# Projections side by side, values on 128 rows, and a third attention in halves, in an eight-core block-of-layers kernel

### What is the reference?

```python
xn = layernorm(x)                                   # x: (2, 2048, 128)
out = x + nystrom_attention(xn) + ffn(xn)

# nystrom_attention, 16 heads of 8, 64 landmarks
attn3 = softmax(q_l @ k.T)                          # 64 x 2048 per head ("third attention")
out = softmax(q @ k_l.T) @ (pinv(softmax(q_l @ k_l.T)) @ (attn3 @ v))

# ffn: six layers, 16 heads of 64, windows of 32 tokens
for i in range(6):
    t = shift_tokens(x)
    q, k, v = split(t @ Wqkv[i])
    q, k = rotary(l2norm(q) * q_scale[i]), rotary(l2norm(k) * k_scale[i])
    attn = softmax(8 * q @ k_window.T + mask)       # each window sees itself and the one before: 32 x 64
    x = (attn @ v_window) @ Wo[i] + x
    x = gated_mlp(layernorm(shift_tokens(x))) + x   # as x = ... + x
```

### What does the change do?

In the third attention, scores, maximum and exponential go in halves of 1024 columns, with the first transposes of the pair before put between the two halves of the scores; the products write four blocks of 32 rows (two pairs of heads' values as weights, one block for each of four tiles of tokens), which are summed by the product with `pick` that was a transpose; ScalarE takes three of the four copies in place of two. In the main loop the order of the projections is v, k, q, one behind the other; the mask and its identity are fp32r and no longer bf16; the probabilities are stored by two copies of 64 rows into a buffer with zeros elsewhere, so that a product of values has 128 rows and 64 columns in place of two with 64 rows and 32 columns; the rotary sums are two whole operations on GpSimd in place of four on halves; the output weights come in one transfer; and the blocks of every engine stand in another order. The core of the diff:

```diff
-        identb = sb("identb", [P, P], bf16)
-        mask = sb("mask", [P, 2, UW], bf16)
+        identr = sb("identr", [P, P], part)
+        mask = sb("mask", [P, 2, UW], part)
...
-            for x in range(2):
-                for h in range(2):
-                    sp.dma_start(wo_sb[rows(x), h:HEADS // 2:2, :], wo[layer, rows(h), x:HEADS // 2:2, :]).then_inc(wo_in, 16)
+            sp.dma_start(wo_sb[:, :, :], wo[layer, :, :, :]).then_inc(wo_in, 16)
...
-                                after(dve, b_s, u.g)
-                                after(dve, b_e, u.g - 2)
-                                nc.vector.tensor_reduce(nmx[:, u.slot:u.slot + 1], s3, AX.X, ALU.max, negate=True).then_inc(b_max, 1)
+                                after(dve, b_max, u.g - 2)
+                                for h in range(2):
+                                    after(dve, b_s, 2 * u.g + h)
+                                    nc.vector.tensor_reduce(nm2[:, u.slot, h:h + 1], s3[h], AX.X, ALU.max, negate=True).then_inc(b_half, 1)
+                                after(dve, b_half, 2 * u.g + 1)
+                                after(dve, b_e, 2 * (u.g - 2) + 1)
+                                nc.vector.tensor_tensor(nmx[:, u.slot:u.slot + 1], nm2[:, u.slot, 0:1], nm2[:, u.slot, 1:2],
+                                                        ALU.min).then_inc(b_max, 1)
...
-                                for j in (2, 3):
-                                    copy_transposed(dve, nc.vector.tensor_copy, u.g, j)
...
+                                after(dve, b_tr, 4 * u.g + 3)
+                                after(dve, b_u, 4 * u.g + 1)
+                                nc.vector.tensor_copy(p3T[:, 1, :], bank[5][:, :]).then_inc(b_pT_dve, 1)
...
-                                for j in (0, 1):
-                                    copy_transposed(act, nc.scalar.copy, u.g, j)
+                                for j in range(3):
+                                    after(act, b_tr, 4 * u.g + j)
+                                    after(act, b_u, 4 * u.g + j - 2)
+                                    nc.scalar.copy(p3T[:, j % 2, :], bank[4 + j % 2][:, :]).then_inc(b_pT_act, 1)
...
-                                nc.scalar.activation(p3[:, u.slot, :], s3, ACT.Exp, bias=nmx[:, u.slot:u.slot + 1],
-                                                     accum_out=sum3[:, u.slot:u.slot + 1]).then_inc(b_e, 1)
+                                after(act, b_sum, u.g - 2)
+                                for h in range(2):
+                                    nc.scalar.activation(p3[:, u.slot, h * SEQ // 2:(h + 1) * SEQ // 2], s3[h], ACT.Exp,
+                                                         bias=nmx[:, u.slot:u.slot + 1],
+                                                         accum_out=sum3[:, u.slot, h:h + 1]).then_inc(b_e, 1)
...
                     def _(pe):
+                        def scores(u, half):
+
+                            after(pe, b_e, 2 * (u.g - 1) + half)
+                            q_hi, q_lo = (q[:, 2 * u.n:2 * u.n + 2, :].rearrange("p h m -> p (h m)") for q in (qlb_hi, qlb_lo))
+                            for c in (2 * half, 2 * half + 1):
+                                k = slice(c * CHUNK, (c + 1) * CHUNK)
+                                nc.tensor.matmul(bank[c][:, :], q_hi, kT_hi[:, k], start=True, stop=False)
+                                nc.tensor.matmul(bank[c][:, :], q_hi, kT_lo[:, k], start=False, stop=False)
+                                last = nc.tensor.matmul(bank[c][:, :], q_lo, kT_hi[:, k], start=False, stop=True)
+                            last.then_inc(b_s, 1)
...
+                        def products(u, j):
+                            if j < 3:
+                                after(pe, b_pT_act, 3 * u.g + j)
+                            else:
+                                after(pe, b_pT_dve, u.g)
+                            for i in range(4):
+                                last = nc.tensor.matmul(
+                                    bank[6][32 * i:32 * i + 32, 0:P], vt[:, 4 * j + i, u.n // 2 * 32:u.n // 2 * 32 + 32],
+                                    p3T[:, j % 2, i * P:(i + 1) * P], start=(j == 0), stop=(j == 3))
+                            last.then_inc(b_u, 1)
...
-                                last.then_inc(b_s, 1)
+                                scores(u, 0)
+                            u = at(1)
+                            if u:
+                                transposes(u, 0)
+                                transposes(u, 1)
+                            u = at(0)
+                            if u:
+                                scores(u, 1)
...
-                                def products(j):
-                                    after(pe, b_pT[j // 2], 2 * u.g + j % 2)
-                                    for i in range(4):
-                                        n = 4 * j + i
-                                        last = nc.tensor.matmul(
-                                            bank[6][0:2 * NDH, 0:P], vt[:, n, u.n * 2 * NDH:(u.n + 1) * 2 * NDH],
-                                            p3T[:, j % 2, i * P:(i + 1) * P], start=(n == 0), stop=(n == BT - 1))
-                                    last.then_inc(b_u, 1)
-
-                                transposes(0)
-                                transposes(1)
-                                products(0)
-                                transposes(2)
-                                products(1)
-                                transposes(3)
-                                products(2)
-                                products(3)
+                                products(u, 0)
+                                transposes(u, 2)
+                                products(u, 1)
+                                transposes(u, 3)
+                                products(u, 2)
+                                products(u, 3)
...
-            pT = buf("pT", [P, 2, 4, P])
+            pT = buf("pT", [P, 2, 4, 4, 2, WIN])
...
-                            for k, used in enumerate((q_used, k_used)):
-                                after(pool, used, u.g)
-                                for hf in range(2):
-                                    dst = rc[:, u.half, k, :, hf * HALF:(hf + 1) * HALF]
-                                    last = nc.gpsimd.tensor_tensor(dst, dst, rs[:, u.half, k, :, (1 - hf) * HALF:(2 - hf) * HALF], ALU.add)
-                            last.then_inc(rot_ready, 1)
+                            after(pool, k_used, u.g)
+                            whole = rc[:, u.half, 1, :, :, :].rearrange("p h f d -> p (h f d)")
+                            nc.gpsimd.tensor_tensor(whole, whole, rs[:, u.half, 1, :, :, :].rearrange("p h f d -> p (h f d)"), ALU.add)\
+                                .then_inc(rot_k, 1)
+                        u = at(0)
+                        if u:
+
+                            after(pool, q_used, u.g)
+                            whole = rc[:, u.half, 0, :, :, :].rearrange("p h f d -> p (h f d)")
+                            nc.gpsimd.tensor_tensor(whole, whole, rs[:, u.half, 0, :, :, :].rearrange("p h f d -> p (h f d)"), ALU.add)\
+                                .then_inc(rot_q, 1)
...
+                            after(act, pT_mm, u.g)
+                            after(act, av_mm, u.g - 2)
+
+                            for x in range(2):
+                                last = nc.scalar.copy(pT[rows(x), u.half, :, :, x, :], bX[rows(x), :].rearrange("p (i j q) -> p i j q", i=4, j=4))
+                            last.then_inc(pT_ready, 1)
...
+                        def rotate(u, k, source, ready, normed, done):
+
+                            by_head = source.rearrange("p (h f d) -> p h f d", f=2, d=HALF)
+                            dve.wait_ge(f_tab, 4 * (u.layer + 1))
+
+                            after(dve, ready, u.g)
+                            after(dve, normed, u.g - 2)
+                            for out, i in ((rc[:, u.half, k, :, :, :], 2 * k), (rs[:, u.half, k, :, ::-1, :], 2 * k + 1)):
+                                last = nc.vector.tensor_tensor(out, by_head,
+                                                               tab[:, u.layer % 2, i, u.t:u.t + 1, :].rearrange("p t (f d) -> p t f d", f=2)
+                                                               .broadcast_to([P, UH, 2, HALF]), ALU.mult)
+                            last.then_inc(done, 1)
...
-                            nc.tensor.matmul(bS[:, :], identb[:, :], mask[:, 0 if u.t == HALO_TILES else 1, :], start=True, stop=True)
+                            nc.tensor.matmul(bS[:, :], identr[:, :], mask[:, 0 if u.t == HALO_TILES else 1, :], start=True, stop=True)
...
-                            if u.half == 0:
-                                pe.wait_ge(w_low, pieces_done(u.layer))
-                                after(pe, xs_low, u.n)
-                            after(pe, v_raw, u.g - 1)
```

(100 more changed lines are left out.)

352 lines of the change are left out of this document (157 added, 195 removed).

### What does the profiler show before the change?

The page is one execution under the profiler, slowest core; times in us unless marked ns, Lnnn a source line. Parts: engine busy times, 40 slices in busy tenths (PEclk is TensorE's granted clock), DMA queues, the critical chain, the costliest instruction groups (busy, mean ns, idle before and its releaser), DMA issues. The chain is left out here.

```text
span 789.7 us, 30430 instructions; the slowest of 8 cores (784.0 to 789.7 us)
## 1 busy us (share of the span) xinstructions
PE 729.9 (92%) x12166; PEld 614.2 (78%) x12166; DVE 655.0 (83%) x1471; ACT 519.9 (66%) x1124; POOL 476.2 (60%) x580
## 2 busy tenths in 40 slices
PE   1789999967999999999999999999999999999994
PEld 0467768845888888888888888888888888888874
DVE  5744444569999999999999999999999999999873
ACT  1623333346677787777887788877877777777654
POOL 0400005278986777777777877787777866665210
PEclk9979999979999999999999999999999999999998
DMA  7400001024222334233342333333242322323100
GB/s 181 82 0 1 1 1 56 4 61 109 76 73 56 83 83 110 59 82 87 93 122 62 88 100 86 101 83 82 74 119 56 82 56 61 87 64 77 28 1 17
DMA packets 47164, 54.09 MB, mean 68 GB/s; under 512 B 13236, under 2 KB 25522, under 8 KB 47026
## 3 DMA queue, kind: packets, MB, share of 16 engines
q1 hardware_dynamic: 47026, 52.17, 25.8%
HBM read 19.31 MB, written 0.33 MB: 25 GB/s over the span
## 5 line engine op out<-in xcount | busy, mean ns | idle before, releaser
L913 POOL TENSOR_TENSOR rc<-rc,rs 128x256 f32<-128x256 f32 x248 | 174.0, 730 | 66.5 <-DVE rs L1126 66.5
L890 POOL TENSOR_TENSOR qkn<-rc,r 128x512 f32<-128x512 f32 x124 | 126.8, 1043 | 25.2 <-DVE r L1210 24.4
L1334 PEld LDWEIGHTS psum<-pT,v 64*64 64x64 f32 x3968 | 120.5, 135 | 9.0 <-issue 5.5
L1334 PE MATMUL psum<-pT,v 64*64 64x32 f32 x3968 | 127.4, 220 | 0.0
L1227 PE MATMUL psum<-wqkv_hi,xs_hi 128*128 128x512 f32 x186 | 87.3, 470 | 5.8 <-POOL xs_lo L920 2.4
L1126 DVE TENSOR_TENSOR rc<-psum,tab 128x512 f32<-128x512 f32 x124 | 84.6, 682 | 7.9 <-ACT sq L953 4.7
L926 POOL TENSOR_TENSOR e<-e,rden 128x512 f32<-128x512 f32 x62 | 65.0, 1049 | 41.2 <-DVE rden L1178 41.2
L1126 DVE TENSOR_TENSOR rs<-psum,tab 128x512 f32<-128x512 f32 x124 | 84.2, 679 | 0.0
L1166 DVE TENSOR_REDUCE ss<-sq 128x16 f32<-128x1024 f32 x62 | 74.9, 1208 | 0.0
L1228 PE MATMUL psum<-wqkv_lo,xs_hi 128*128 128x512 f32 x186 | 74.4, 400 | 0.0
L1229 PE MATMUL psum<-wqkv_hi,xs_lo 128*128 128x512 f32 x186 | 74.3, 400 | 0.0
(11 more groups left out here) (187 smaller groups left out, 1747.6 us busy)
## 6 DMA issues: line engine op xcount, KB each, us to landing
v<-vtok SPq DMA_DIRECT2D x186, 128.0 KB, 2.4
stage<-in_L_ffn_Wqkv SPq DMA_DIRECT2D x36, 256.0 KB, 2.9
v<-vtok SPq DMA_DIRECT2D x124, 64.0 KB, 2.1
wo_sb<-in_L_ffn_Wo SPq DMA_DIRECT2D x24, 128.0 KB, 3.1
w_sb<-in_L_ffn_W SPq DMA_DIRECT2D x6, 341.0 KB, 3.5
xtok<-in_hidden SPq DMA_DIRECT2D x2, 512.0 KB, 5.6
consts<-in_constants SPq DMA_DIRECT2D x1, 849.0 KB, 10.8
w_sb<-in_L_ffn_W SPq DMA_DIRECT2D x6, 128.0 KB
```

The costliest lines, as they stand in the source:

```text
L890: nc.gpsimd.tensor_tensor(qkn[:, k, :, :], rc[:, u.half, k, :, :], r[:, u.half, k * UH:(k + 1) * UH].unsqueeze(2).broadcast_to([P, UH, DH] ...
L913: last = nc.gpsimd.tensor_tensor(dst, dst, rs[:, u.half, k, :, (1 - hf) * HALF:(2 - hf) * HALF], ALU.add)
L1334: last = nc.tensor.matmul(by_head[rows(x), a, h, w, :], v2[rows(x), u.slot, w, u.half, a * 2 + h, :], pT[rows(x), u.half, a * 2 + w // 2, ...
```

### How long did it take before?

| | |
|---|---|
| time, median of 3 (range) | 791.71 us (790.93 to 793.13) |
| profiled execution: its own time, span of the profile | 792.53 us, 789.7 us |
| granted TensorE clock, cores | 0.981 to 0.990 |
| busy over the span: PE, DVE, ACT, POOL | 92%, 83%, 66%, 60% |
| DVE work of L1126 (rotary tables), four operations of 128x512 in a unit | 0.68 us each |
| POOL work of L913 (rotary sums), 248 of 128x256 | 174.0 us, 730 ns each |
| ACT copy of the probabilities from PSUM (L987), 128x512 | 595 ns each |

### What was expected?

The prediction took TensorE and VectorE together to hold the main loop, with nothing taken off VectorE. From 791.7 us it took 12 us for the loop and 15 us for the third attention: 765 us, between 744 and 786 us.

### Faster or slower?

The kernel now needs 2.7% more time.

The changed kernel takes 813.3 us (810.9 to 813.6, four runs) against 791.3 us: a ratio of 1.027, with a 95% interval of 1.024 to 1.029. It is slower, by 22 us.

What follows compares the result with a forecast made beforehand.

Steps and rivals of the forecast that it cites:

- fewer gaps by the new order: Main loop: with GpSimd's shorter sums and about 0.2 us from value products, put at 0.2 us a unit in all.
- 12 us gain in the loop: Main loop: 0.2 us saved on each of 62 units, 12 us off the kernel's time.
- The counter-case that it named: Main loop: new order and ScalarE's second copy make VectorE wait, 0.5 us a unit, 808 us; slower overall had chance 0.11.
- What bounds the loop: Main loop: TensorE and VectorE both nearly full; VectorE's work unchanged, so at most 0.4 us a unit, 25 us, is won.
- The product of values: Main loop: loads on 128 rows cost about 61 ns, 32 of them 1.95 us a unit, about 0.2 us saved.
- The third attention: Before the main loop: cheaper products bring a pair from 8.6 to 6.7 us, about 1.9 us for eight pairs, 15 us.
- column blocks run side by side: Third attention: read from query-key products at 17 ns each; in four blocks 32 records should cost about 1.3 us.

### Why was the prediction wrong?

The prediction was 765 us, from 744 to 786, with faster at 0.84. Measured were 813.3 us, against 791.3 us before.

**The main cause.** The order of the blocks is what made the kernel slower: with every part of the change kept and the old order of the main loop restored it took 749.1 us. About half of that loss is in the drain. The change puts the blocks of the first attention's five own tiles at the end of every step on each engine. There they form one serial round, TensorE's scores, VectorE's softmax, ScalarE's exponential, ScalarE's copy of the tile before, TensorE's products, with nothing of the last units left beside it. Steps of the drain, which had been 7.0 to 9.6 us long, grew to as much as 15.7 us, and the drain from 67.9 to 99.8 us. With these blocks alone put back the drain was 72.9 us and the kernel took 785.9 us in place of 813.3. A part of the 27 us is TensorE's clock: behind each wait the same 16 product records took 3.4 to 3.8 us at a granted clock of 0.50 to 0.57, where they had taken 2.0 to 2.1 us at 1.00; over the five steps that is 8 us. The page "PSUM — Partial Sum Buffer" of the Trainium skill, in "Engine vs sequencer instructions", calls the queues of ScalarE, VectorE and GpSimd strictly first in, first out; the trace agrees for ScalarE, as a copy whose source was ready at 769.0 us started at 771.1 us, behind an exponential that was ahead of it in the written order.

**The step that failed** is "fewer gaps by the new order", of which I made part of a 12 us gain in the loop, with nothing at all for the drain. In place of fewer gaps the order cost 27 us in the loop and 33 us in the drain, against a kernel with the same parts in the old order, which took 749.1 us. The prediction had looked only at stretches that were full and had not asked what a block's place does where the pipeline runs empty. The counter-case that it named (the new order and ScalarE's second copy of the probabilities make waits, 0.5 us a unit, 808 us) was right that the order makes waits, and by luck near in time: it placed the whole loss in the loop, which grew by only 7.6 us over the kernel before, and had nothing for the drain's 32 us. It blamed the copy in part, which did no harm: values on 128 rows with that copy, alone in the kernel before, made it 777.6 us.

**What bounds the loop** was read rightly for the old order. The prediction said that the change takes nothing off VectorE, which lets the loop gain at most 25 us, whatever TensorE saves. With the values product alone it gained 11.0 us, and with all parts in the old order 19.6 us, and VectorE was busy for 291 of 300 us both times. Under the new order it gained nothing: in 300 us of it TensorE stands idle for 29 us and VectorE for 43 us. There VectorE's work did become less, 8.3 us a unit where it was 9.0, so it was no longer the bound that the prediction took it for; the last part below shows from which operations.

**The product of values** was mis-sized. The prediction took loads of weights to cost by columns unless their rows differ, and gave 1.95 us a unit, 0.2 us saved. Measured were 1.16 us a unit, 0.94 us saved: 992 loads on all 128 rows cost 32 ns each, like the 30 ns of loads on 64. Here the products alternate between two column halves, and their loads overlap the products. The page "TensorE: Matmul & The Clock Gate" of the Trainium skill says in "The mechanism" that a load overlaps running products only where the row group differs. The trace disagrees: every load here has all rows, each lasts 139 ns, and 992 of them were done in 31.8 us beside 36.1 us of products. The output projection's loads fill the whole array, and they too overlap: 248 of them, 191 ns each, were done in 30.1 us beside 33.6 us of products. The same section of the Trainium skill also has loads into a background weight buffer pulled ahead of running products, which the trace does not contradict.

**The third attention** was right in mechanism and too small in size: I gave 15 us, and the main loop starts 20 us earlier. The products came to 53 ns a record where I had 41 (1.3 us for 32), and a pair takes 7.1 us where I took 6.7; but the pair's length before was taken as 8.6 us from seven maxima in a window of 60 us, of which one had begun ahead of it. The maxima start 9.4 us apart, so a pair became 2.4 us shorter and not 1.9. That column blocks run side by side was read from query-key products, which lie in two row halves too and so could not show it alone; these products with all 128 rows do. Column blocks of 32 made them 2.4 times as cheap (126 to 53 ns). The page "TensorE: Matmul & The Clock Gate" of the Trainium skill, in "Measured speedup vs the span model", has 2.38 for three such blocks of 512 columns; the trace has nearly that for four of 128.

**What stays open** is which blocks cost the loop its 27 us. With the own tiles' blocks in their old places, undoing the order of the projections gave back 3 us of loop, and undoing the place of the weight cast nothing. In the changed loop TensorE waits for the copy of v ahead of the q projection for 26.7 us in 300, but moving the q projection behind other work raised the time to 836.1 us: ScalarE, which needs that projection next, then waited 22.1 us for it where it had waited 6.8 us, so the wait was not room for work. With the own tiles' blocks and the projections back in their old order ScalarE's exponential, late in its step, kept VectorE's sum waiting 24.1 us in 300; that this holds the loop was not tried. Nor were the fp32r mask and the whole rotary sums tried one without the other.

### What carries over to other kernels?

In a software pipeline the place of a block has to be judged twice, in the full pipeline and in the drain: a block that is present only while the pipeline runs empty wants its round trips spread through the step, with other work between its parts. When a change brings both new work and a new order, try the new work in the old order first; here that was worth 42 us and the order cost 64. And a wait at the head of an engine's list is not room until it is known that nobody waits for the work behind it.

### What did the runs show of the hardware that was not expected?

- Weight loads and products on all 128 rows that alternate between two column halves cost 32 ns a load and 36 ns a product record of 128x64 with 64 columns, against 30 and 32 ns for records on 64 rows with 32 columns, which have a quarter of the work. No run has the same products without the alternation.
- A running operation of GpSimd can hold up a small one of VectorE. `r<-r,ss`, on 128x16, took 904 ns on average in the kernel with all parts in the old order and 1012 ns with the values product alone, but 175 ns in the changed kernel; 33 x (904 - 175) ns is 24 us in 300, on the engine that is nearest to full. In the kernel before, this and two more small operations of a unit took 503, 494 and 289 ns, in the changed kernel 175, 166 and 175 ns. From 300 to 600 us of the changed kernel GpSimd was idle each of the 31 times that VectorE did this operation, and it took 0.17 to 0.18 us. In the kernel with all parts in the old order GpSimd was at work all 33 times; 6 lasted under 0.2 us, and each of the 27 others ended within 0.04 us of the end of a GpSimd operation, as this pair does:

```profile
442.25 1.07 DVE L1230 SCALAR_TENSOR_TENSOR r<-r,ss 128x16 f32<-128x16 f32 x1
...
442.24 1.04 POOL L951 TENSOR_TENSOR e<-e,rden 128x512 f32<-128x512 f32 x1 [0.94 <-DVE rden L1207]
```

  No run moved GpSimd's operation alone, so what this would give the loop is not shown.
- Waits of TensorE of two or three microseconds can cost more than their length. In the loop its clock fell from 1.00 to 0.98 by the change (0.96 with the own tiles put back), and behind a wait of 2.5 us from 481.0 us its granted clock fell to 0.50 from 484 to 487 us: the transposes of the probabilities took 1.05 us there, where they take 0.60 us at other times.
